# Moving the row statistics ahead of the edge scans, and all row scaling from ScalarE's copies to GpSimd

## The chip, the core and the metric

One core of a Trainium2 chip runs the whole kernel. The metric is the device time of one execution in microseconds (us), the median over the runs. Names of engines: PE is TensorE (PEld its weight loads), DVE is VectorE, ACT is ScalarE, POOL is GpSimd, SP is SyncE, which here only issues transfers.

## The reference, cut to what matters

```python
# N = 6250 nodes, D = 256, E = 100000 edges
def gnn(x):                       # x already layer-normalised
    support = x @ W.T + b                              # 6250 x 256
    messages = support[dst] * edge_weight[:, None]
    return segment_sum(messages, src, 6250)
x = x + gnn(layernorm(x))
lstm = LSTM(layernorm(x))         # one sequence of 6250 steps, hidden size 256
w = (argmax(lstm @ W_lin.T + b_lin) as 0 or 1) * lstm
inc = cumsum(w)
x = x + 2 * lstm + (inc - w) * fw_att + (inc[-1] - inc) * bw_att
```

`layernorm(x)` is (x - mean) / sqrt(var + 1e-5) over the 256 entries of a row.

## The kernel before

The 6250 rows of x lie in SBUF as 125 segments (partitions) of 50 rows each, so "tile t" of the first projection ("support", t = 0 to 49) is row t of each segment: 125 x 256. The stages, in order of time:

1. *Counts and scans.* Masks of the edges (L797) are summed by PE, and DVE scans and combines the sums (L838 to L877), with three short products on PE in between (`cnt_r`, `runs`, `ends_r`, `ends_t`). At its end it raises `base_r`. SP then copies two digits of every base into rows of the masks (L371, six copies, semaphore `digits`), and PE may start the ranks.
2. *Row statistics.* DVE takes 50 `bn_stats` (L893) and computes 1/sqrt(var + eps) of all rows (L895 to L907) into `rstd`; `scaled` tells the others.
3. *Ranks.* For each of 40 chunks of edges PE makes two products (`ranks`, L1460) and DVE reduces each from PSUM (`take_ranks`, L914). DVE then unpacks positions (L922 to L935) and spreads block numbers (L938), and PE makes eight products from them (`blocks_of`, L1467).
4. *First portion.* For k = 0 to 9 DVE builds one-hot matrices (L964, L969, L975), PE permutes the chunk (L1485), DVE copies the records (L987), and POOL adds them to a scratch in DRAM with two indirect transfers (`add_blocks`, L463), of which each step waits for those of the step before.
5. *Records.* SP loads the records (`load_records(0)`, L387), DVE unpacks them, and the gathers of support rows and the products by tile begin (POOL L492, PE L1514, DVE L1046); the second portion of 30 chunks is permuted in this stage. The second layer and the LSTM follow.

The support is made alongside stages 1 to 4. For a tile t, PE multiplies (`support(t)`, L1433) and transposes the rows of tile t + 2 (`turn_rows`, L1422); ACT copies the product from PSUM to `raw(t)` in `pr` (`copy_support`) and then the transposed rows (L578); POOL completes it (`finish_support`) and SP stores groups of four tiles (L378). `pr` holds two groups, so ACT's copy of tile 4g waits until group g - 2 is stored (`st0`). The mean is taken out by centred weights, so a tile needs only its scale `rstd` and the bias. In the kernel before, tiles 0 to 7 (`UNSCALED`) are copied plain by ACT and scaled by POOL (L470) ahead of the bias (L472); from tile 8 on ACT scales while it copies (L589) and POOL only adds the bias.

Every engine works its own program in order. PE's program places the supports by four constants: `FORE` tiles ahead of the ranks, `RANKING` among them (one in every fourth chunk), `MID` behind them, `BESIDE` in each of the ten steps of the first portion, and what is left behind those steps. POOL has the first `FORE + RANKING + MID` tiles ahead of its first `add_blocks`, then `BESIDE` behind each, then the rest. SP has, in this order: all loads of inputs, the wait for `base_r` and the six copies of digits, then for each group of four tiles a wait for `pr_r` and two stores, then the wait for the records and their load.

## Time and profile before

| | us |
|---|---|
| three runs | 1853.58, 1850.32, 1852.84 |
| median | 1852.84 |
| the profiled execution: its time | 1853.58 |
| the profiled execution: its span, first to last instruction | 1851.8 |
| busy in the span: PE, DVE, POOL | 1388.0, 1365.8, 1204.2 |
| busy in the span: PEld, ACT | 1154.8, 543.2 |
| mean granted TensorE clock | 0.885 of full speed |

The profiled execution is one of the three runs. Shares of busy time are means over stages with different limits. The stages that the change touches end about 240 us after the start.

### The profile page before, as it was taken

The page shows a single profiled execution, that of the slowest core. Times are in us where ns is not written, and L with a number is a line of the kernel's source. Part 1 is how long each engine was busy: PE and PEld are TensorE (multiplying, and loading weights), DVE is VectorE, ACT ScalarE, POOL GpSimd, SP SyncE. Part 2 cuts the span into 40 slices and gives each one's busy share as a digit, 9 for nine tenths or more (in the row PEclk, how much of TensorE's full clock was granted, in tenths as well). Part 3 has the DMA queues.
Part 4 walks back from the last instruction along what each step waited for, and adds up shares of the span by engine and source line. Part 5 has one row for each costly group of instructions (what it writes and reads, how often), then busy time and mean ns, then how long its engine had stood idle before and what let it go on. Part 6 is the DMA issues. An engine that isn't in the chain of part 4 may idle for free.

```text
span 1851.8 us, 34357 instructions
## 1 busy us (share of the span) xinstructions
PE 1388.0 (75%) x8625; PEld 1154.8 (62%) x8625; DVE 1365.8 (74%) x4146; ACT 543.2 (29%) x1869; POOL 1204.2 (65%) x1275
## 2 busy tenths in 40 slices
PE   5587744554555458998988888889889878999991
PEld 2345533443444333787777777777777668899991
DVE  7979778888888955677777777777777644566665
ACT  1112200000000000333333333333333346666660
POOL 0304867777777757777777777777777700477772
PEclk9778967777777775899999999999999999999995
DMA  8101343333333643444444444444444763333334
GB/s 210 26 23 35 50 137 76 79 79 74 80 79 74 77 61 106 128 137 141 144 138 138 139 137 139 139 136 139 138 137 137 109 124 114 113 113 112 113 101 139
DMA packets 77430, 202.26 MB, mean 109 GB/s; under 512 B 28529, under 2 KB 30790, under 8 KB 76392
## 3 DMA queue, kind: packets, MB, share of 16 engines
q0 software_dynamic: 53808, 116.85, 27.3%
q1 hardware_dynamic: 23584, 84.98, 14.2%
q8 instruction: 15, 0.25, 0.1%
q14 instruction: 23, 0.19, 0.0%
HBM read 160.49 MB, written 41.10 MB: 109 GB/s over the span
## 4 chain that ended last, share of the span: by engine, by line
PE 27%; POOL 24%; DVE 22%; issue 17%; DVEq 3%; DMA 3%; ACT 3%; SPq 0%; POOLq 0%; ACTq 0%
POOL big_a L522 22%; PE bank L1565 10%; DVE big_a L975 7%; PE bank L1485 5%; PE bank L1539 5%; PE bank L1514 4%; PE bank L1558 1%; DVEq L1049 1%; DVE big_c L1166 1%; ACT big_c L669 1%; DVE big_c L1171 1%; DVE listed L914 1%; ACT bank L662 1%; DVE stats L893 1%; PE bank L1433 1%
## 5 line engine op out<-in xcount | busy, mean ns | idle before, releaser
L522 POOL DMA_INDIRECT big_a<-support_scratch,stg_g x636 | 608.3, 956 | 207.0 <-issue 192.3
L1539 PE MATMUL bank<-big_a,big_c 128*125 128x256 f32 x1272 | 412.3, 416 | 92.0 <-issue 51.0
L1565 PE MATMUL bank<-big_c 128*128 128x125 f32 x3648 | 457.2, 277 | 26.9 <-DVE big_c L1171 23.8
L1565 PEld LDWEIGHTS bank<-big_c 128*128 128x128 f32 x3648 | 446.7, 192 | 48.7 <-issue 36.0
L1046 DVE TENSOR_TENSOR big_b<-big_b,bank 125x256 f32 x881 | 366.5, 416 | 132.0 <-PE bank L1539 82.9
L1040 DVE TENSOR_SCALAR big_c<-consts_sb,listed 128x125 f32<-128x125 f32 x881 | 318.8, 362 | 73.4 <-PE bank L1539 62.1
L1539 PEld LDWEIGHTS bank<-big_a,big_c 128*125 128x125 f32 x1272 | 202.7, 197 | 179.2 <-DVE big_c L1040 113.1
L492 POOL DMA_INDIRECT big_a<-support_scratch,stg_g x245 | 236.2, 964 | 82.2 <-issue 69.2
L1485 PE MATMUL bank<-big_a 125*128 125x192 bf16 x800 | 119.5, 332 | 214.1 <-DVE big_a L975 214.1
L1485 PEld LDWEIGHTS bank<-big_a 125*128 125x128 bf16 x800 | 100.4, 132 | 237.5 <-DVE big_a L975 229.4
L1558 PEld LDWEIGHTS bank<-xt,w_ih 128*128 128x128 f32 x1600 | 213.3, 195 | 13.8 <-ACT xt L578 1.9
L1558 PE MATMUL bank<-xt,w_ih 128*128 128x125 f32 x1600 | 214.0, 278 | 1.7 <-ACT xt L578 1.7
L604 ACT CAST stg_g<-listed 128x12 uint32 (+4 forms) x84 | 15.8, 190 | 472.4 <-PE bank L1514 387.4
L669 ACT ACTIVATE big_c<-big_c 128x125 f32<-128x125 f32 x228 | 70.4, 309 | 233.5 <-DVE big_c L1166 233.5
L1514 PE MATMUL bank<-big_a,big_c 128*125 128x256 f32 x490 | 129.0, 414 | 11.6 <-DMA big_a<-support_scratch,stg_g 9.1
L640 ACT ACTIVATE pr<-bank,gate_bias 128x125 f32<-128x125 f32 x400 | 113.3, 367 | 75.1 <-PE bank L1558 74.4
L537 POOL TENSOR_TENSOR listed<-listed 125x256 f32<-125x256 f32 x50 | 36.5, 729 | 142.7 <-DVE listed L1295 142.5
L648 ACT COPY bank<-pr 128x500 f32<-128x500 f32 x228 | 126.6, 573 | 3.2
L975 DVE TENSOR_TENSOR big_a<-big_a,bank 125x3840 bf16<-125x3840 bf16 x30 | 124.3, 4142 | 0.0
L662 ACT ACTIVATE big_c<-bank 128x250 f32<-128x250 f32 x128 | 48.3, 378 | 241.7 <-PE bank L1565 241.7
L1514 PEld LDWEIGHTS bank<-big_a,big_c 128*125 128x125 f32 x490 | 94.6, 208 | 37.0 <-issue 12.9
L463 POOL DMA_INDIRECT record_scratch<-stg_r,stg_i x60 | 95.6, 1593 | 21.5 <-issue 16.8
(226 smaller groups left out, 1658.4 us busy)
## 6 DMA issues: line engine op xcount, KB each, us to landing
pr<-gate_input_scratch SPq DMA_DIRECT2D x64, 508.0 KB, 3.4
gate_input_scratch<-pr SPq DMA_DIRECT2D x50, 508.0 KB
big_a<-support_scratch,stg_g POOLq DMA_INDIRECT x881, 2.8
out<-big_a SPq DMA_DIRECT2D x5, 1120.0 KB
support_scratch<-pr SPq DMA_DIRECT2D x12, 448.0 KB
big_b<-in_x SPq DMA_DIRECT2D x2, 1904.0 KB
big_b<-in_x SPq DMA_DIRECT2D x1, 1792.0 KB
w_ih<-in_w_ih SPq DMA_DIRECT2D x1, 1024.0 KB
```

The costliest lines, as they stand in the source:

```text
L492: pool.indirect_dma_start(out=ring[:, s, :], out_offset=None, in_=sup_d, in_offset=bass.IndirectOffsetOnAxis(ap=stg_g[:, q, j:j + 1], axis ...
L522: pool.indirect_dma_start(out=ring[:, s, :], out_offset=None, in_=sup_d, in_offset=bass.IndirectOffsetOnAxis(ap=stg_g[:, q, n:n + 1], axis ...
L640: ins = nc.scalar.activation(gate_in[q][:, 4 * x + c, 2:XW], bank[2 + x][:, c * SEGS:(c + 1) * SEGS], ACT.Identity, bias=bias[:, 4 * x + c ...
L648: nc.scalar.copy(bank[b + x][:, 0:4 * SEGS].rearrange("p (c k) -> p c k", c=4), gate_in[q][:, 4 * x:4 * x + 4, w:w + SEGS]).then_inc(seede ...
L975: V.tensor_tensor(col_v[:, q].rearrange("p c k n e -> p (c k n e)"), col_h[:, q].rearrange("p c (o n) e -> p c o (n e)", o=1).broadcast_to ...
L1040: V.tensor_scalar(oneh[:, s % HOTS, 0:SEGS], iota[:, 0:SEGS], src_of[:, ds(t, 1)], w_of[:, ds(t, 1)], ALU.is_equal, ALU.mult).then_inc(oh_ ...
L1046: V.tensor_tensor(at, at, bank[4 + s % PSR][0:SEGS, 0:D], ALU.add).then_inc(added, 1)
L1485: ins = mm(bank[q][:, 0:6 * NPOS], slot_h[:, q, c // 2, :, c % 2], col_v[:, q, c // 2, :, :, c % 2].rearrange("p k n -> p (k n)"), start=c ...
L1514: mm(bank[4 + s % PSR][0:SEGS, 0:D], oneh[:, s % HOTS, 0:SEGS], ring[:, s % RING, :], start=True, stop=True).then_inc(prod, 1)
L1539: mm(bank[4 + s % PSR][0:SEGS, 0:D], oneh[:, s % HOTS, 0:SEGS], ring[:, s, :], start=True, stop=True).then_inc(prod, 1)
L1558: ins = mm(bank[2 + x][:, c * SEGS:(c + 1) * SEGS], w_ih[:, k, g:g + P], xt[:, q, k, 0:SEGS], start=k == 0, stop=k == 1)
L1565: return mm(bank[b + x][:, c * SEGS:(c + 1) * SEGS], w_hh[:, k, g:g + P], h_s[:, q, k, :], start=False, stop=True, skip_group_check=True)
```

## The change

- The block of row statistics and the computation of `rstd` (L887 to L908) moves in DVE's program from behind the comparison of tile numbers (L885) to ahead of the scans (L836).
- `UNSCALED` goes away: ACT copies every tile plain, without waiting for `scaled`, and POOL scales every tile and adds the bias, with a semaphore between the two.
- `FORE, RANKING, MID, BESIDE` go from 8, 10, 8, 2 to 12, 10, 10, 1. With 50 tiles, 8 are left behind the first portion, where there were 4.
- On PE, six supports come ahead of the product that needs `cnt_r`, and one more between that product and the one that needs `ends_r`.

```diff
@@ -47,8 +47,7 @@
 OU = 10
 PIECES = (0, 17, 34, NB)
 STORED = 4
-FORE, RANKING, MID, BESIDE = 8, 10, 8, 2
-UNSCALED = 2 * STORED
+FORE, RANKING, MID, BESIDE = 12, 10, 10, 1
 GUESS = 0x5F3759DF
 HALVES = TIL[1] // PACE
 EPS = 1e-5
@@ -466,9 +465,8 @@
 
             def finish_support(t):
                 pool.wait_ge(raw_r, t + 1)
-                if t < UNSCALED:
-                    G.tensor_scalar(raw(t), raw(t), rstd[0:SEGS, t:t + 1], None, ALU.mult).then_inc(times_r, 1)
-                    pool.wait_ge(times_r, t + 1)
+                G.tensor_scalar(raw(t), raw(t), rstd[0:SEGS, t:t + 1], None, ALU.mult).then_inc(times_r, 1)
+                pool.wait_ge(times_r, t + 1)
                 G.tensor_tensor(raw(t), raw(t), b_gnn[0:SEGS, :], ALU.add).then_inc(pr_r, 1)
 
             pool.wait_ge(scaled, 1)
@@ -583,18 +581,12 @@
                 g = t // STORED
                 if g >= 2 and t % STORED == 0:
                     act.wait_ge(st0[g % 2], 32 * (g // 2))
-                if t < UNSCALED:
-                    nc.scalar.copy(raw(t), bank[6 + t % 2][0:SEGS, 0:D]).then_inc(raw_r, 1)
-                else:
-                    nc.scalar.activation(raw(t), bank[6 + t % 2][0:SEGS, 0:D], ACT.Copy, scale=rstd[0:SEGS, t:t + 1]
-                                         ).then_inc(raw_r, 1)
+                nc.scalar.copy(raw(t), bank[6 + t % 2][0:SEGS, 0:D]).then_inc(raw_r, 1)
 
             for t in range(2):
                 copy_transposed(t, t, xt_p, pj, xt_r, True, 4 + t)
             act.wait_ge(edges_read, 1)
             for t in range(NB):
-                if t == UNSCALED:
-                    act.wait_ge(scaled, 1)
                 copy_support(t)
                 if t + 2 < NB:
                     copy_transposed(t + 2, t % 2, xt_p, pj, xt_r, False, 4 + t % 2)
@@ -831,6 +823,28 @@
                 V.scalar_tensor_tensor(w_gnn[:, k, :], bank[7][:, 0:D], -1.0 / D, w_gnn[:, k, :], ALU.mult, ALU.add
                                        ).then_inc(centred, 1)
 
+            def rows(a):
+                return a[0:SEGS, :]
+
+            for i, loaded in enumerate(load_x):
+                dve.wait_ge(loaded, 32)
+                for b in range(PIECES[i], PIECES[i + 1]):
+                    V.bn_stats(stats[0:SEGS, b, :], x1[:, b, :])
+            link(V.memset(pause[:, 0:1], 0.0))
+            V.tensor_tensor(rows(var), stats[0:SEGS, :, 2], stats[0:SEGS, :, 5], ALU.add)
+            link(V.tensor_tensor(rows(sums), stats[0:SEGS, :, 1], stats[0:SEGS, :, 4], ALU.subtract))
+            link(V.scalar_tensor_tensor(rows(sums), rows(sums), D / 4.0, rows(sums), ALU.mult, ALU.mult))
+            link(V.tensor_tensor(rows(var), rows(var), rows(sums), ALU.add))
+            V.tensor_scalar(rows(tmp), rows(var), 1.0 / D, EPS, ALU.mult, ALU.add)
+            link(V.tensor_scalar(rows(var), rows(var), -0.5 / D, -0.5 * EPS, ALU.mult, ALU.add))
+            link(V.tensor_scalar(rows(sums).bitcast(i32), rows(tmp).bitcast(i32), 1, None, ALU.arith_shift_right))
+            link(V.tensor_scalar(rows(rstd).bitcast(i32), rows(sums).bitcast(i32), -1.0, float(GUESS), ALU.mult,
+                                 ALU.add))
+            for n in range(3):
+                link(V.tensor_tensor(rows(sums), rows(rstd), rows(rstd), ALU.mult))
+                link(V.tensor_tensor(rows(sums), rows(sums), rows(var), ALU.mult))
+                link(V.scalar_tensor_tensor(rows(rstd), rows(sums), 1.5, rows(rstd), ALU.add, ALU.mult))
+            V.memset(pause[:, 2:3], 0.0).then_inc(scaled, 1)
 
 
             dve.wait_ge(counted, 1)
@@ -883,29 +897,6 @@
                 ins = V.tensor_scalar(tile_ge[:, TFROM[p]:TFROM[p] + TIL[p]], tile_iota[:, 0:TIL[p]],
                                       ends_col[:, p:p + 1], None, ALU.is_ge)
             ins.then_inc(ge_done, 1)
-
-            def rows(a):
-                return a[0:SEGS, :]
-
-            for i, loaded in enumerate(load_x):
-                dve.wait_ge(loaded, 32)
-                for b in range(PIECES[i], PIECES[i + 1]):
-                    V.bn_stats(stats[0:SEGS, b, :], x1[:, b, :])
-            link(V.memset(pause[:, 0:1], 0.0))
-            V.tensor_tensor(rows(var), stats[0:SEGS, :, 2], stats[0:SEGS, :, 5], ALU.add)
-            link(V.tensor_tensor(rows(sums), stats[0:SEGS, :, 1], stats[0:SEGS, :, 4], ALU.subtract))
-            link(V.scalar_tensor_tensor(rows(sums), rows(sums), D / 4.0, rows(sums), ALU.mult, ALU.mult))
-            link(V.tensor_tensor(rows(var), rows(var), rows(sums), ALU.add))
-            V.tensor_scalar(rows(tmp), rows(var), 1.0 / D, EPS, ALU.mult, ALU.add)
-            link(V.tensor_scalar(rows(var), rows(var), -0.5 / D, -0.5 * EPS, ALU.mult, ALU.add))
-            link(V.tensor_scalar(rows(sums).bitcast(i32), rows(tmp).bitcast(i32), 1, None, ALU.arith_shift_right))
-            link(V.tensor_scalar(rows(rstd).bitcast(i32), rows(sums).bitcast(i32), -1.0, float(GUESS), ALU.mult,
-                                 ALU.add))
-            for n in range(3):
-                link(V.tensor_tensor(rows(sums), rows(rstd), rows(rstd), ALU.mult))
-                link(V.tensor_tensor(rows(sums), rows(sums), rows(var), ALU.mult))
-                link(V.scalar_tensor_tensor(rows(rstd), rows(sums), 1.5, rows(rstd), ALU.add, ALU.mult))
-            V.memset(pause[:, 2:3], 0.0).then_inc(scaled, 1)
 
             posf2 = [posf, part_f]
 
@@ -1439,13 +1430,15 @@
             cnt, ends = tab[:, 0, :], tab[:, 2, :]
             for t in range(2):
                 turn_rows(t)
+            for t in range(FORE // 2):
+                support(t)
             pe.wait_ge(cnt_r, 1)
             mm(bank[2][0:CHUNKS, 0:BB], earlier, cnt, start=True, stop=True)
             mm(bank[2][0:CHUNKS, P:P + BB], same, cnt, start=True, stop=True).then_inc(runs, 1)
-            support(0)
+            support(FORE // 2)
             pe.wait_ge(ends_r, 1)
             mm(bank[3][0:NB, 0:2], ends[:, 0:NB], leader, start=True, stop=True).then_inc(ends_t, 1)
-            for t in range(1, FORE - 2):
+            for t in range(FORE // 2 + 1, FORE - 2):
                 support(t)
             pe.wait_ge(ge_done, 1)
             mm(bank[2][0:1, 0:512], turn[:], tile_ge[:, 0:512], start=True, stop=True)
```

## Rows read from the trace of the kernel before

**Rows 1.** The chain of waits: start us, us, what it went through.
```profile
...
54.71 16.34 DVE stats L893 x50
75.00 0.69 DVE listed L914
...
141.37 1.00 DVE listed L922
...
206.10 3.27 DMA record_scratch<-stg_r,where_b
...
232.34 4.17 POOL pr L472 x6
237.85 2.76 DMA big_a<-record_scratch
...
```

**Rows 2.** Timeline of DVE: start us, us, instruction, [idle before <-releaser].
```profile
...
40.37 0.76 DVE L831 SCALAR_TENSOR_TENSOR w_gnn<-bank,w_gnn 128x256 f32<-128x256 f32 x2
...
79.56 0.68 DVE L914 TENSOR_REDUCE listed<-bank 125x20 f32<-125x500 f32 x1 [1.86 <-PE bank L1460]
80.16 0.67 DVE L914 TENSOR_REDUCE w_ih<-bank 125x20 f32<-125x500 f32 x1
...
85.13 0.68 DVE L914 TENSOR_REDUCE listed<-bank 125x20 f32<-125x500 f32 x1 [0.61 <-PE bank L1460]
...
```

**Rows 3.** Two stretches: busy PE, PEld, DVE, ACT, POOL; clock; DMA share; GB/s.
```profile
...
46.00:48.00 2.00, 2.00 (x8) 1.37 (x7) 1.72 (x11) 0.73 (x2) 0.00 (x0) 0.50 0.01 4
94.00:97.00 3.00, 2.84 (x9) 2.14 (x9) 1.54 (x3) 0.27 (x1) 0.00 (x0) 0.53 0.00 0
...
```

**Rows 4.** Timeline of SP's queue: issue of transfers.
```profile
...
53.83 0.86 SPq L371 DMA_DIRECT2D big_a<-xn  x1
...
57.73 0.65 SPq L371 DMA_DIRECT2D big_c<-listed  x1
82.18 16.60 SPq L378 DMA_DIRECT2D support_scratch<-pr  x6
...
```

**Rows 5.** Timeline of PE around the first ranks.
```profile
...
61.77 1.09 PE L1460 MATMUL bank<-big_a,rank_b 127*125 127x500 bf16 x2 [4.12 <-DMA big_c<-listed]
...
76.78 1.91 PE L1433 MATMUL bank<-w_gnn,xt 128*125 128x256 f32 x4
...
78.90 1.04 PE L1460 MATMUL bank<-big_a,rank_b 127*125 127x500 bf16 x2
...
83.64 1.03 PE L1433 MATMUL bank<-w_gnn,xt 128*125 128x256 f32 x4
...
```

**Rows 6.** Timeline of ACT, copy of tile 8.
```profile
...
85.42 0.47 ACT L589 ACTIVATE pr<-bank,rstd 125x256 f32<-125x256 f32 x1 [27.30 <-DMA support_scratch<-pr]
...
```

**Rows 7.** Line L470, POOL's scaling: duration ns min/median/max, first and last start.
```profile
...
L470 POOL TENSOR_SCALAR pr<-pr,rstd x8: 923/924/940, 75.3 to 87.3; 125x256 f32<-125x256 f32 x8
...
```

**Rows 8.** Timeline of POOL.
```profile
...
144.24 6.69 POOL L472 TENSOR_TENSOR pr<-pr,b_gnn 125x256 f32<-125x256 f32 x6 [0.35 <-ACT pr L589]
169.01 2.64 POOL L463 DMA_INDIRECT record_scratch<-stg_r,where_b  x1 [18.08 <-DVE stg_r L987]
...
207.31 2.00 POOL L472 TENSOR_TENSOR pr<-pr,b_gnn 125x256 f32<-125x256 f32 x2
...
```

**Rows 9.** Timeline of DVE, with POOL idle (first row) and beside POOL.
```profile
...
34.69 0.58 DVE L818 TENSOR_SCALAR w_ih<-pr 125x800 int32<-125x800 int32 x1
...
144.87 0.99 DVE L931 TENSOR_SCALAR big_a<-big_a 125x800 int32<-125x800 int32 x1
...
150.38 5.21 DVE L938 TENSOR_TENSOR big_a<-chunk_blocks,consts_sb 40x500 f32<-40x500 f32 x8
...
232.72 3.21 DVE L1022 TENSOR_TENSOR gate_bias<-bias_and_logit_columns 128x8 f32<-128x8 f32 x1
...
```

**Rows 10.** The chain of waits, second portion.
```profile
...
254.59 1.78 PE bank L1485 x20
...
266.81 3.38 PE bank L1485 x20
...
```

## The prediction

> **What bounds the kernel now.** The change touches only the first 240 us, in which edges are sorted and the first projection ("support") is made, so I read that stretch first, in the chain of waits [rows 1]. The reader is to see that it is one serial line: 50 row statistics (L893) on DVE, then the loop of ranks, whose reads by DVE (L914) run from 75.00 to 141.37, then ten portion steps, then six additions on POOL (232.34), then the load of the records, after which everything else starts. What is added here arrives whole at the end, unless another engine hides it. Next, DVE's own timeline [rows 2] gives the moved block: it runs from 54.6 to the first L914 at 75.00, so 20.4 us. The queue of SP and the timelines of PE, ACT and POOL [rows 4 to 8] show what was hidden behind it. Last come the rows in which POOL and DVE hold each other up [rows 9], because the change gives POOL more than twice the work for each tile.
>
> The sum is made against the profiled execution, 1853.58 us; the median of the three runs is 0.74 us lower, and they span 3.3 us. Within 0.2% (3.7 us) nothing can be told from no change.
>
> **1. Statistics ahead of the scans.** DVE does the same instructions, 20.4 us of them, but from 41.1 on (behind L831), when the x loads are all but in: from 46 us on the DMA engines are at 0.01 [rows 3], and the block needs its last third only 11 us after its start. So the scales are ready at 61.5, not 75.0, and L838 to L885 come 20.4 us later. Before, this block covered another chain: SP's six copies of digits, issued from 53.83 to 58.38 once base_r was there, landed at 61.77, where PE makes the first rank product [rows 4, 5], 13 us before DVE came for it. That cover is gone. Uncovered, base_r is at 53.8 + 20.4 = 74.2, the digits land at 82.2, and the first L914, about 0.7 later, starts at 82.9 instead of 75.00: +7.9.
>
> **2. Two stores end up behind base_r.** SP is in order: its wait for base_r and the six copies stand ahead of the loop of support stores. Scales at 61.5 let POOL finish tiles 0 to 3 at 68.6 and 4 to 7 at 75.4 (1.71 us a tile, below), but their first store is issued only at 74.2 + 4.6 = 78.8. ACT may copy tile 8 when that store has landed; before, this took from 82.18 to 85.42 [rows 4, 6], 3.2 us, so now 82.0. PE's order is now support(10), support(11), ranks(0): support(10) needs tile 8 copied and the transpose copied behind it, 0.8 us, so it starts at 82.9. A support with its transposes took from 76.78 to 78.90 = 2.12 us where PE had been idle, at the lower of its two clocks, and about 1.1 at the higher (83.64) [rows 5]. PE has been idle here too: 2 x 2.12, ranks(0) at 87.1, the first L914 at 87.6, +12.6 in all. Back comes part of the stall at the first support inside the loop: DVE stood 1.86 us there, and 0.61 where the clock was up [rows 2], as it should be by then: 1.3. I take **+11** at the end of the rank loop; the ends are +7 (stores no later than the digits, the supports at the high clock) and +13.
>
> **3. Supports moved between stages.** Twelve before the ranks instead of 8, 10 among them as before, 10 behind them instead of 8, one a portion step instead of two, 8 at the end instead of 4. On PE the two more behind the ranks cost about 2.2 us, under the 9 us of DVE's table work that PE waits for there (L922 at 141.37, L938 at 150.38 [rows 1, 9]): nothing; without that cover, 2.2. In a portion step PE has one support less, but the chain does not go through PE's supports there: no gain.
>
> **4. POOL scales every tile.** ACT's copy gets 0.1 us shorter, off the path. POOL pays a scale of 0.92, an addition of 0.72 and a handover; eight scales started from 75.3 to 87.3, so 12.0 / 7 = 1.71 us a tile [rows 7], against 4.17 / 6 = 0.70 for an addition alone [rows 1].
> - Portion steps: behind the second scatter POOL does 1.74 instead of 1.43 us. Before, its two additions ended at 207.31 + 2.00 = 209.31 [rows 8], just when the scatter landed (206.10 + 3.27 = 209.37, [rows 1]). There is no slack: +0.25 in about five steps that this sets, **+1.2**. Ends 0 and +4 (all ten, and as much again on DVE).
> - End of the stage: behind the last scatter were six additions, 4.17 us. Now there are nine tiles (one of the last step, eight behind): 9 x 1.71 = 15.4. SP loads the records only after the last support store, so all of it counts: **+11.2**. ACT's wait for a free half of pr does not add: tile 48 needs tiles 40 to 43 stored, some 8.5 us into this tail, and POOL reaches it at 12. Ends +10 and +13.
>
> **5. POOL against DVE.** No row shows this directly: POOL's scaling ran beside L914, which reads PSUM, and cost DVE nothing. Beside other work POOL does cost. From L931 (144.87) to L938 (150.38) DVE needed 5.5 us for four operations of about 0.6 us (L818, same shape, POOL idle) and one of 1.0, and the eight L938 5.2 for 4.8: a loss of 2.5 us beside six additions, 4.3 us of POOL work, so 0.6 us for each us of it. And the tiny L1022 took 3.21 us, as long as additions followed each other without a gap [rows 8, 9].
> - Tiles 0 to 7: POOL now works from 61.7 to about 75.4 beside the scans and tables L838 to L877; before, it stood idle there. From 64.0 on, when two long scans from PSUM are over, 11 us x 0.6 = 6.6, less what reads PSUM: **+6** on base_r, on the path. Ends 0 and +10.
> - Tiles 22 to 31: 10 x 1.64 = 16.4 us of POOL beside L930 to L975, 9.8 lost against 2.5: **+7**. Ends 0 and +14. The first scatter, 28 us behind the last rank (169.01, [rows 8]), waits for DVE as before; POOL is through some 8 us ahead of it.
>
> The Trainium skill, page "SBUF — State Buffer", section "Who interferes with whom", has it that GpSimd and VectorE share one pair of ports, and that a VectorE instruction in a two-port mode or with two SBUF inputs and a GpSimd one that reads SBUF never run side by side: the later fully blocks. L1022 agrees; L931 to L935, which lost less than half a us each, show a milder side. The rule taken word for word gives the second rival.
>
> **Sum:** 11 + 6 + 7 + 1.2 + 11.2 = 36.4. 1853.6 + 36.4 = 1890.0, on the median **1889.3 us**, 2% slower. All later stages start from the same semaphores and keep their length.
>
> **Rivals.**
> - *Little contention* (0.17): the two terms of part 5 are +1 each. 11 + 2 + 1.2 + 11.2 = 25: 1878. For it: scaling beside L914 cost nothing. Against: L1022.
> - *DVE gets in once per POOL tile* (0.18), at the handover between scale and addition. Beside tiles 1 to 7 seven table operations get through, and the remaining 7 us of the table follow at 76.9: base_r +9.6. Beside tiles 22 to 31 about ten (L930 to L969) get through at 1.71 each plus their own time: +14. 11 + 9.6 + 14 + 1.2 + 11.2 = 47: 1900. For it L1022, against it L931 to L935.
> - *TensorE's clock stays up in the rank loop* (0.08). 80 reads at 0.60 us from start to start [rows 2] are 48 of the loop's 66.4 us; the other 18 are ten stalls, nearly all of the long kind (a stretch with one had a granted clock of 0.53 [rows 3]). All of the short kind gives back 10 x 1.25 = 12, less the 1.3 counted: 1879. Against: the clock fell again and again, and three executions agree within 3.3 us.
> - *Faster* (0.03): TensorE's clock in the second portion, behind 245 us. There the 20 matmuls of L1485 are on the chain with 3.38 us, once with 1.78 [rows 10]. The kernel reaches this stage with another history of PE's work; were it high, 1.6 us come back in each of 30 steps, 48 at most. It ends on the other side when more than 22 of the 30 run high. Nothing points to it, since that portion is issued as before.
> - *The tail is hidden* (0.02): if the records' load waited for something later than POOL's tail, 11.2 fall away, with little contention 14 stay: 1867. The chain shows nothing else there.
>
> My forecast has 0.52. **Range:** 1870 to 1903, from no contention with a high clock to full blocking with the longer start. Faster 0.03, same 0.02, slower 0.95: the two largest terms that do not rest on contention give 17 us at their low ends.
>
> **What would show it.** The first L1460 at about 93 (87.1 + 6), with ACT's copy of tile 8 released by a store just ahead; L914 over at about 158; L852 to L876 and L930 to L938 longer than before on the same shapes; a tail on POOL of nine scales and nine additions, 15.4 us, and the load of records at 274 instead of 237.85; from there the same lengths. I am wrong if the tables keep their length beside POOL's scaling, if the tail is not named by the chain, or if the stages behind 240 us change theirs.

## The result, and the profile of the changed kernel

The changed kernel takes **1881.63 us** (median of 4 runs, 1879.62 to 1883.30) against 1852.87 us before (4 runs, 1850.32 to 1853.58), a ratio of **1.0157 [1.0140, 1.0175]**: 28.8 us slower. Its profiled execution took 1882.26 us with a span of 1880.4 us and a mean granted clock of 0.879, against 1853.58, 1851.8 and 0.885.

The line numbers have moved by some ten: statistics L893 to L832, read of ranks L914 to L905, first line behind them L922 to L913, one-hot matrices L964, L969, L975 to L955, L960, L966, copy of records L987 to L978, scatter L463 to L462, scale L470 to L468, bias L472 to L470, copies of digits L371 to L370, stores L378 to L377, ranks L1460 to L1453, supports L1433 to L1424.

First the chain of waits (start us, us, what), which answers to [rows 1].

```profile
...
41.17 16.34 DVE stats L832 x50
...
77.96 0.86 SPq L370
...
82.56 0.50 SPq L377
83.11 3.34 DMA support_scratch<-pr
...
157.68 1.17 POOL pr L468
...
190.08 1.90 POOL record_scratch L462
...
250.89 0.99 POOL pr L468
...
267.61 2.53 DMA big_a<-record_scratch
...
```

It is the same serial line with two new members: a store of the support (83.11) ahead of the first rank read, and POOL's scales and additions (157.68 to 190) between the ranks and the first scatter. Read off at the same marks in both traces, the difference is booked like this:

| mark (us) | before | changed | this part of the line |
|---|---|---|---|
| first rank read | 75.00 | 92.30 | +17.3 |
| end of the rank reads | 141.37 | 157.06 | -1.6 |
| first one-hot matrix (L964, L955) | 155.51 | 170.84 | -0.4 |
| first scatter issued | 169.01 | 190.08 | +5.7 |
| last scatter issued | 230.79 | 249.34 | -2.5 |
| load of the records | 237.85 | 267.61 | +11.2 |
| end of the span | 1851.8 | 1880.4 | -1.2 |

The way to the first read can be followed in the timelines of SP, ACT, PE and DVE (start us, us, instruction, [idle before <-releaser]); they answer to [rows 4, 5, 6 and 2].

```profile
...
82.56 12.06 SPq L377 DMA_DIRECT2D support_scratch<-pr  x6
...
86.53 0.37 ACT L584 COPY pr<-bank 125x256 f32<-125x256 f32 x1 [16.47 <-DMA support_scratch<-pr]
...
87.23 2.07 PE L1424 MATMUL bank<-w_gnn,xt 128*125 128x256 f32 x4 [7.44 <-ACT xt L576]
...
89.51 1.92 PE L1424 MATMUL bank<-w_gnn,xt 128*125 128x256 f32 x4
...
92.30 0.68 DVE L905 TENSOR_REDUCE listed<-bank 125x20 f32<-125x500 f32 x1 [13.45 <-PE bank L1453]
...
95.37 0.68 DVE L905 TENSOR_REDUCE listed<-bank 125x20 f32<-125x500 f32 x1 [0.61 <-PE bank L1453]
...
113.27 0.68 DVE L905 TENSOR_REDUCE listed<-bank 125x20 f32<-125x500 f32 x1 [1.86 <-PE bank L1453]
...
```

SP issues the first copy of a digit at 77.96 (the chain), the last of six is out by 82.5, and only then comes the first store (82.56). ACT has waited 16.47 us for it, PE waits for ACT (7.44 us), makes two supports at 2.07 and 1.92 us, and DVE has stood 13.45 us when it reads at 92.30. In the loop the stall at a support is 0.61 us three times (95.37, 100.84, 106.30) and 1.86 to 1.73 in the seven from 113.27 on; before it was 0.61 twice and long in the other eight. The stretch of 15 us behind the first read shows the clock (busy PE, PEld, DVE, ACT, POOL; granted clock; DMA share; GB/s), first before, then in the changed kernel: 0.97 of full speed, so nearly all of it at 2.4 GHz, where the kernel before had 0.81.

```profile
...
75.00:90.00 15.00, 11.67 (x35) 6.12 (x36) 12.28 (x21) 1.37 (x4) 14.06 (x18) 0.81 0.12 39
...
```

```profile
...
92.00:107.00 15.00, 11.14 (x40) 5.39 (x38) 12.86 (x22) 2.18 (x7) 5.71 (x8) 0.97 0.11 34
...
```

The second place is POOL ahead of the first scatter. Its timeline answers to [rows 8]:

```profile
...
170.33 5.05 POOL L470 TENSOR_TENSOR pr<-pr,b_gnn 125x256 f32<-125x256 f32 x1
...
184.47 1.79 POOL L470 TENSOR_TENSOR pr<-pr,b_gnn 125x256 f32<-125x256 f32 x1
186.25 2.82 POOL L468 TENSOR_SCALAR pr<-pr,rstd 125x256 f32<-125x256 f32 x1
...
190.08 1.90 POOL L462 DMA_INDIRECT record_scratch<-stg_r,where_b  x1 [0.20 <-issue]
...
```

An addition that takes 0.72 us alone took 5.05, a scale of 0.92 us took 2.82. DVE at the same time:

```profile
...
170.84 0.47 DVE L955 TENSOR_TENSOR big_a<-big_c,slot_iota 125x640 bf16<-125x640 bf16 x1
171.24 1.48 DVE L960 TENSOR_TENSOR big_a<-big_c,slot_iota 125x2560 bf16<-125x2560 bf16 x1
172.64 2.14 DVE L966 TENSOR_TENSOR big_a<-big_a,big_c 125x3840 bf16<-125x3840 bf16 x1
...
183.44 0.41 DVE L978 TENSOR_REDUCE stg_r<-bank 128x32 f32<-128x96 f32 x2
...
185.61 2.68 DVE L966 TENSOR_TENSOR big_a<-big_a,big_c 125x3840 bf16<-125x3840 bf16 x1
...
196.73 0.17 DVE L948 TENSOR_TENSOR where_b<-big_a,block_no 128x10 uint32<-128x10 f32 x1
...
```

L955, L960 and L966 follow one another without a gap from 170.84 to 174.78, and POOL's addition, which had begun 0.5 us ahead of them, ends 0.6 us behind them. The scale of 186.25 ends at 189.07, 0.78 behind the end of L966 (188.29). It can also go the other way: POOL's addition of 184.47 ends at 186.26, and L966, begun at 185.61 beside it, takes 2.68 us instead of 2.14. The ten tiles 22 to 31 took POOL from 157.68 to 189.89, 3.2 us a tile instead of 1.71. The first records were being copied by DVE at 183.44 (L978), 6.6 us before POOL issued the first scatter.

The third place is the portion steps. POOL's timeline before, one step and the last scatter:

```profile
...
203.48 2.32 POOL L463 DMA_INDIRECT record_scratch<-stg_r,where_b  x1 [0.88 <-DMA record_scratch<-stg_r,where_b]
...
210.23 2.28 POOL L463 DMA_INDIRECT record_scratch<-stg_r,where_b  x1 [0.91 <-DMA record_scratch<-stg_r,where_b]
...
230.79 1.55 POOL L463 DMA_INDIRECT record_scratch<-stg_r,where_b  x1 [0.30 <-issue]
...
```

and in the changed kernel, where the step before began at 209.27:

```profile
...
214.79 0.73 POOL L470 TENSOR_TENSOR pr<-pr,b_gnn 125x256 f32<-125x256 f32 x1
215.69 1.60 POOL L462 DMA_INDIRECT record_scratch<-stg_r,where_b  x1 [0.16 <-issue]
...
```

A step took 6.75 us (203.48 to 210.23) and takes 6.42 (209.27 to 215.69). Before, POOL stood idle 0.91 us between its two additions and the next scatter; now 0.16 us. The issue of a step's first transfer takes 1.60 us instead of 2.3.

POOL's timeline behind the last scatter (249.34) shows the tail, nine scales and nine additions to 266.32:

```profile
...
249.34 1.54 POOL L462 DMA_INDIRECT record_scratch<-stg_r,where_b  x1 [0.30 <-issue]
...
265.60 0.72 POOL L470 TENSOR_TENSOR pr<-pr,b_gnn 125x256 f32<-125x256 f32 x1
...
```

### The profile page after: what moved, and what is told of

It reads as the page before. It is cut to its first block, busy times and chain, and to the rows that moved or that the text cites. A ratio compares the mean times of both kernels' runs of the same rounds, so it can differ in the third digit from the quotient of the medians.

```text
span 1880.4 us, 34399 instructions
## 1 busy us (share of the span) xinstructions
PE 1401.6 (75%) x8625; PEld 1162.5 (62%) x8625; DVE 1363.4 (73%) x4146; ACT 539.5 (29%) x1869; POOL 1258.8 (67%) x1317
## 3 DMA queue, kind: packets, MB, share of 16 engines
q1 hardware_dynamic: 23584, 84.98, 13.8%
## 4 chain that ended last, share of the span: by engine, by line
PE 29%; POOL 26%; DVE 19%; issue 16%; DMA 4%; DVEq 3%; ACT 3%; SPq 0%; POOLq 0%; ACTq 0%
POOL big_a L520 17%; PE bank L1558 10%; PE bank L1532 7%; DVE big_a L966 4%; PE bank L1478 4%; PE bank L1551 3%; POOL big_a L490 3%; PE bank L1507 3%; POOL record_scratch L462 2%; DVEq L1040 2%; POOL pr L468 2%; DVE big_c L1157 1%; POOL pr L470 1%; DMA record_scratch<-stg_r,where_b 1%; ACT big_c L661 1%
## 5 line engine op out<-in xcount | busy, mean ns | idle before, releaser
L468 POOL TENSOR_SCALAR pr<-pr,rstd 125x256 f32<-125x256 f32 x50 | 62.8, 1257 | 115.9 <-DVE pause L847 59.8
L966 DVE TENSOR_TENSOR big_a<-big_a,bank 125x3840 bf16<-125x3840 bf16 x30 | 124.3, 4144 | 0.0
```

The lines of the kernel that those rows point to most:

```text
L966: V.tensor_tensor(col_v[:, q].rearrange("p c k n e -> p (c k n e)"), col_h[:, q].rearrange("p c (o n) e -> p c o (n e)", o=1).broadcast_to ...
```

## The experiments

Twelve kernels were run, each beside runs of the kernel before on the same chip; every ratio is to that kernel. Unless it says "kernel before", an edit was made on the changed kernel.

### One store ahead of the digits

```diff
+            def store_support(g):
...
+            store_support(0)
             sp.wait_ge(base_r, 1)
...
-            for g in range(-(-NB // STORED)):
+            for g in range(1, -(-NB // STORED)):
+                store_support(g)
```

> The changed kernel, but SP issues the store of support tiles 0 to 3 ahead of its wait for base_r instead of behind the six copies of digits. Theory (the store behind the digits holds ACT's copy of tile 8 and with it support(10), support(11) and the first rank product): the store lands near 72 us instead of 86.5, the two supports are done before the digits land, the first rank read starts near 86.5 instead of 92.3, and the time falls from 1881.6 by 5.7 to about 1876. Rival (the two supports only fill time in which PE would wait anyway, or what is won there is lost at POOL's backlog ahead of the first scatter): within 2 us of 1881.6.

Measured: 1877.25 us, ratio 1.0132 [1.0117, 1.0148], so 4.4 us less than the changed kernel. SP's and DVE's timelines:

```profile
...
68.98 0.75 SPq L371 DMA_DIRECT2D support_scratch<-pr  x2
...
86.67 0.68 DVE L909 TENSOR_REDUCE listed<-bank 125x20 f32<-125x500 f32 x1 [7.32 <-PE bank L1457]
...
91.14 0.68 DVE L909 TENSOR_REDUCE listed<-bank 125x20 f32<-125x500 f32 x1 [1.75 <-PE bank L1457]
...
```

The store goes out at 68.98, the digits a little later than in the changed kernel (78.25), and the first read starts at 86.67 instead of 92.30. So the store behind the digits, with the two supports that wait for it, costs 5.6 us there. The rank loop then takes 68.4 us instead of 64.8, because all its ten stalls are of the long kind (the first is 1.75 at 91.14): the stretch behind the first read has a granted clock of 0.74, where the changed kernel had 0.97. At the load of the records 1.8 us of the gain are left (265.80 against 267.61). The medians differ by 4.4, between the 5.7 of the theory and the rival's 2; where the rest comes from was not found.

```profile
...
87.00:102.00 15.00, 12.10 (x30) 6.42 (x31) 10.96 (x19) 1.49 (x4) 3.30 (x4) 0.74 0.11 34
...
```

### ACT scales again from tile 8, or from tile 42

The lines that the change took from `copy_support`, `finish_support` and ACT's loop are back, with `UNSCALED` at 8 in one kernel and at 42 in the other:

```diff
+UNSCALED = 8
...
+                if t < UNSCALED:
                     nc.scalar.copy(raw(t), bank[6 + t % 2][0:SEGS, 0:D]).then_inc(raw_r, 1)
+                else:
+                    nc.scalar.activation(raw(t), bank[6 + t % 2][0:SEGS, 0:D], ACT.Copy, scale=rstd[0:SEGS, t:t + 1]
+                                         ).then_inc(raw_r, 1)
```

> The changed kernel with the scaling undone: from tile 8 on ACT scales in its copy, POOL only adds. Statistics stay ahead of the scans and the counts stay at 12, 10, 10, 1. Theory: the first rank read stays at 92.3 (tiles 0 to 7 are scaled by POOL as before), POOL's backlog of 5.4 us ahead of the first scatter goes, the tail shrinks from 15.4 to 6.3 or at most 7.5: 1881.6 - 5.4 - 8.5 = about 1868. Rival A (the scaling costs only in the tail): about 1873. Rival B (POOL's scaling is what makes the whole change slow): about 1853.

> The changed kernel, but tiles 42 to 49, those behind the first portion, are scaled by ACT in its copy and POOL only adds the bias. Theory (POOL's tail is on the path with its full length): the tail shrinks from 15.4 us to 1.7 + 8 x 0.70 = 7.3, or to some 8.5 if ACT's copy of tile 48 must wait for a store, so the time falls by 7 to 8 us to about 1874. Rival (PE, ACT and the stores of the last tiles take nearly as long as POOL did): under 2 us.

Measured: from tile 8, 1873.28 us, ratio 1.0116 [1.0101, 1.0132], 8.4 us less than the changed kernel; from tile 42, 1876.03 us, 1.0131 [1.0116, 1.0147], 5.6 less. POOL's timeline from tile 8 on ACT, around the first scatter:

```profile
...
159.62 6.78 POOL L472 TENSOR_TENSOR pr<-pr,b_gnn 125x256 f32<-125x256 f32 x6
183.30 2.64 POOL L463 DMA_INDIRECT record_scratch<-stg_r,where_b  x1 [16.91 <-DVE stg_r L986]
...
```

POOL is done at 166.4 and waits 16.91 us for DVE's records. From the first one-hot matrix (169.81) to the first scatter it is 13.5 us, as in the kernel before, not 19.2. The records are loaded 13.7 us earlier than in the changed kernel. With only tiles from 42 on scaled by ACT, the backlog stays (first scatter at 188.1, 2.0 earlier, 0.5 of it at the first read and 1.5 in the rank loop) and the tail shrinks:

```profile
...
249.86 4.80 POOL L472 TENSOR_TENSOR pr<-pr,b_gnn 125x256 f32<-125x256 f32 x7
255.71 1.40 POOL L472 TENSOR_TENSOR pr<-pr,b_gnn 125x256 f32<-125x256 f32 x2 [1.04 <-ACT pr L589]
...
```

It ends at 257.1 instead of 266.3; 7.1 us of these 9.2 are the shorter tail. In both traces the saving at the load of the records (13.7 and 9.2 us) is larger than that of the medians (8.4 and 5.6). The profiled executions were themselves the fastest of their kernels by 5.8 and 5.9 us (1867.26, the next 1873.08; 1869.31, the next 1875.17). Only they have a trace, so where the others spent these us was not found. This matters for the reading: the theory gave 1868 and 1874, and by its median of 1873.28 the first kernel is where rival A put it (1873, the scaling costs only in the tail). That the backlog costs 5.7 us at the first scatter is shown by the traces, here and with the old counts below; that it costs as much in the median of the whole kernel is not shown.

### Old counts, POOL scaling all tiles

```diff
-FORE, RANKING, MID, BESIDE = 12, 10, 10, 1
+FORE, RANKING, MID, BESIDE = 8, 10, 8, 2
```

> The changed kernel with the counts of before, 8, 10, 8, 2, so 6 tiles behind the last scatter instead of 9, but two scaled tiles on POOL in each portion step. Theory: 5.7 us come back at the first rank read (no support needs tile 8 there), about 5 us come back ahead of the first scatter (8 tiles instead of 10), the tail is 10.3 instead of 15.4, but each of the nine portion steps gets some 1.7 us of POOL longer, +15: 1881.6 - 5.7 - 5 - 5 + 15 = about 1881. Rival (POOL has room in the portion steps): about 1866.

Measured: 1890.05 us, 1.0206 [1.0193, 1.0220], 8.4 us more than the changed kernel where 1881 had been expected and the rival gave 1866: both missed. The first read came earlier (84.9). With eight scaled tiles behind the ranks instead of ten, POOL was done at 175.4, when DVE began to copy the first records (175.36), and from the first one-hot matrix to the first scatter (176.7) it was 13.9 us, nearly the 13.5 of before: the backlog is gone, as the expectation had it. But from the first scatter to the last it took 84.1 us against 61.8 before and 59.3 in the changed kernel. That is 25 us more than in the changed kernel, where 15 had been expected. What such a step looks like is shown below by the kernel with the scaling alone, which also took 84.1 us.

### Each part alone, put into the kernel before

Statistics alone: the block L887 to L908 moves as in the change, and nothing else.

> The kernel before with one part of the change alone: the row statistics ahead of the scans. Theory (the statistics were the cover of the digits' copies; POOL's scaling of tiles 0 to 7 now runs beside DVE's tables): first rank read 7.9 us later for the lost cover and some 3 us for the tables, nothing of it comes back: 1852.6 + 11 = about 1863. Rival (the scales being ready 13.5 us sooner brings as much as the cover costs): within 2 us of 1852.6.

Measured: 1862.51 us, 1.0050 [1.0034, 1.0067]. The expectation was 1863. The first read came at 84.7, 9.7 us later than before: the first digit is copied at 76.3, 2.1 us later than the 74.2 that the prediction worked out without POOL's work, and the other 7.6 are the lost cover.

Counts alone:

```diff
-FORE, RANKING, MID, BESIDE = 8, 10, 8, 2
+FORE, RANKING, MID, BESIDE = 12, 10, 10, 1
...
+            for t in range(FORE // 2):
+                support(t)
             pe.wait_ge(cnt_r, 1)
...
-            support(0)
+            support(FORE // 2)
...
-            for t in range(1, FORE - 2):
+            for t in range(FORE // 2 + 1, FORE - 2):
```

> The kernel before with one part alone: the counts 12, 10, 10, 1 and PE's order of the first supports. Theory (support(10) and support(11) stand ahead of the first rank product and need tile 8, which waits for the first store, landed at 85.4): first rank read near 91 instead of 75, the tail has nine additions instead of six (+2.1), the portion steps a little shorter: 1852.6 + 16 = about 1868, so these four numbers cost as much as half of the whole change with no scaling and no statistics moved. Rival (the counts are harmless by themselves and cost only together with POOL's scaling): within 4 us of 1852.6.

Measured: 1878.17 us, 1.0126 [1.0106, 1.0147], so +24 instead of +16. The timelines of PE and DVE name what had been left out:

```profile
...
49.12 0.38 PE L1422 MATMUL bank<-consts_sb,big_b 125*128 125x125 f32 x2
...
49.93 0.20 DVE L851 TENSOR_SCALAR chunk_tables_i<-bank 40x50 int32<-40x50 f32 x1 [4.89 <-PE bank L1446]
...
90.96 2.07 PE L1433 MATMUL bank<-w_gnn,xt 128*125 128x256 f32 x4 [30.55 <-ACT xt L578]
...
```

PE makes six supports ahead of the product that needs `cnt_r`, and DVE waits 4.89 us for that product; the digits go out 4.8 us later than before. Then support(10) waits for the first store (30.55 us on PE), and the first read comes at 96.0. In the changed kernel the moved statistics cover those six supports: with POOL held back (below) the first digit goes out at 74.07, which is 20.2 us later than before, no more than the 20.4 us of the moved block.

Scaling alone:

```diff
-                if t < UNSCALED:
-                    G.tensor_scalar(raw(t), raw(t), rstd[0:SEGS, t:t + 1], None, ALU.mult).then_inc(times_r, 1)
-                    pool.wait_ge(times_r, t + 1)
+                G.tensor_scalar(raw(t), raw(t), rstd[0:SEGS, t:t + 1], None, ALU.mult).then_inc(times_r, 1)
+                pool.wait_ge(times_r, t + 1)
...
-                if t == UNSCALED:
-                    act.wait_ge(scaled, 1)
```

> The kernel before with one part alone: POOL scales all tiles, counts 8, 10, 8, 2. Theory (POOL is on the path in the portion steps and in the tail): portion steps some 22 us longer in sum, as with two scaled tiles a step in the run of the old counts, tail 10.3 instead of 4.2: 1852.6 + 28 = about 1881. Rival (POOL's scaling is mostly hidden and only the tail counts): about 1859.

Measured: 1884.17 us, 1.0162 [1.0144, 1.0181], +30. POOL's timeline over one step of the first portion, with two scaled tiles in it:

```profile
...
196.02 3.32 POOL L462 DMA_INDIRECT record_scratch<-stg_r,where_b  x1 [0.16 <-issue]
...
200.67 1.53 POOL L468 TENSOR_SCALAR pr<-pr,rstd 125x256 f32<-125x256 f32 x1
...
203.99 1.79 POOL L470 TENSOR_TENSOR pr<-pr,b_gnn 125x256 f32<-125x256 f32 x1
205.95 3.33 POOL L462 DMA_INDIRECT record_scratch<-stg_r,where_b  x1 [0.16 <-issue]
...
```

From scatter to scatter it is 9.9 us, against 6.75 in the kernel before (203.48 to 210.23). The two scales and two additions behind the second scatter take it from 200.67 to 205.78, 5.1 us, where two additions took 2.0 [rows 8], and the first scatter's issue takes 3.32 us on top. The first portion takes 84.1 us, 22 more than before, which is what had been expected (1881 in all). So `BESIDE` of 1 instead of 2 is what makes POOL's scaling bearable, and this is why undoing the counts made the changed kernel slower.

The three parts alone add 9, 24 and 30 us, 63 in all; together they add 29. The traces show two reasons. With one tile a step the first portion takes 24.8 us less than with two scaled ones (59.3 against 84.1). And the first read is 9.7 us late with the statistics alone and 21.0 with the counts alone, but 17.3 with everything, as the delays lie partly beside one another.

### Statistics back behind the scans

```diff
-            for i, loaded in enumerate(load_x):
...
-            V.memset(pause[:, 2:3], 0.0).then_inc(scaled, 1)
...
             ins.then_inc(ge_done, 1)
+            for i, loaded in enumerate(load_x):
...
+            V.memset(pause[:, 2:3], 0.0).then_inc(scaled, 1)
```

> The changed kernel with the row statistics back behind the comparison of tile numbers. Theory: base_r is early again and nothing of the tables is slowed, but with 12 supports ahead of the ranks the first rank product waits for the first store, now landed at 85.4, about 1 us sooner than in the changed kernel: the first rank read starts near 91 instead of 92.3 and the time stays within 3 us of 1881.6. Rival (the moved statistics cost their 11 us here too): about 1870.

Measured: 1887.96 us, 1.0183 [1.0166, 1.0200], 6.3 us more than the changed kernel, where the theory had stayed within 3; the rival's 1870 is off by 18. What the theory left out is the wait for PE's six supports: DVE stands 5.96 us for the product behind them, the first digit is copied at 60.2 (53.8 before), and the first read comes at 97.5, later than with the statistics ahead (92.3). So with the new counts, moving the statistics ahead looks like a gain: by the ratios of some 5 us, with intervals that just overlap, and by 2.1 us at the load of the records (269.76 against 267.61).

### POOL held back until the bases are there

```diff
             pool.wait_ge(scaled, 1)
+            pool.wait_ge(base_r, 1)
```

> The changed kernel, but POOL begins its first tile only when base_r is up, so that it stands idle beside DVE's tables. Theory (POOL's scaling slowed the tables by 3.7 us): SP's first copy of digits is issued near 74.3 us instead of 77.96. Tiles 0 to 3 are then complete near 81.3, their store is down near 84.6 instead of 86.5, the first rank read starts near 90.4 instead of 92.3, and the time falls by some 2 us. Rival (the tables are late for another reason, such as their waits for PE's short products): the first copy stays near 78 and the time rises by 3 us or more, since the store is later.

Measured: 1880.20 us, 1.0155 [1.0139, 1.0171]. DVE's and SP's timelines here:

```profile
...
73.37 0.67 DVE L892 CAST listed<-w_ih 40x1000 bf16<-40x1000 int32 x1
...
74.07 0.86 SPq L370 DMA_DIRECT2D big_a<-xn  x1
...
```

and DVE's in the changed kernel, for the same instruction (here L891):

```profile
...
76.85 1.08 DVE L891 CAST listed<-w_ih 40x1000 bf16<-40x1000 int32 x1
...
```

With POOL idle it takes 0.67 us and the first digit goes out at 74.07, close to the 74.2 of the prediction; beside POOL's work on its first tiles it takes 1.08 and the digit goes out at 77.96. The contention on the tables costs 3.9 us. The total changed by 1.4 us only, since POOL's first four tiles, and with them the first store, then came later (first read at 90.3).

### Ten ahead of the ranks, twelve behind

```diff
-FORE, RANKING, MID, BESIDE = 12, 10, 10, 1
+FORE, RANKING, MID, BESIDE = 10, 10, 12, 1
```

> The changed kernel with the counts 10, 10, 12, 1: supports 10 and 11 no longer stand ahead of the first rank product, two more stand behind the ranks. Theory (two limits in a row: first the store that releases tile 8, then POOL's scaled tiles ahead of the first scatter): the first rank read starts near 86.6 instead of 92.3, but POOL now has 12 scaled tiles behind the ranks instead of 10 and each takes 1.7 to 3.2 us beside DVE, so the first scatter is at 188 to 191 as against 190.1, and the time stays within 3 us of 1881.6. Rival (POOL's backlog is not what holds the first scatter; DVE's records are): the 5.7 us arrive at the end, about 1876.

Measured: 1883.65 us, 1.0167 [1.0146, 1.0189], the changed kernel's time within the intervals. The first read came at 87.1, 5.2 us earlier, and the first scatter at 190.71, no earlier at all (190.08). POOL's timeline ahead of it:

```profile
...
178.59 4.15 POOL L468 TENSOR_SCALAR pr<-pr,rstd 125x256 f32<-125x256 f32 x1
...
185.54 4.15 POOL L468 TENSOR_SCALAR pr<-pr,rstd 125x256 f32<-125x256 f32 x1
...
190.71 1.90 POOL L462 DMA_INDIRECT record_scratch<-stg_r,where_b  x1 [0.20 <-issue]
...
```

Two of its scales took 4.15 us. Of the 5.2 us won ahead of the ranks the rank loop takes 1.6 (66.4 us against 64.8) and POOL's backlog of twelve tiles behind it the rest, as the theory had it. DVE has a stall of its own here: 4.14 us for the product of block numbers, which PE makes behind its twelve supports. It is not what counts, since DVE copies the first records at 184.16 and POOL is done only at 190.5, but it shows that PE's supports behind the ranks are not free in any number.

### Two ways to fewer supports in the tail, in the kernel before

```diff
-FORE, RANKING, MID, BESIDE = 8, 10, 8, 2
+FORE, RANKING, MID, BESIDE = 8, 10, 12, 2
```

and in a second kernel 8, 5, 13, 2.

> The kernel before with MID 12 instead of 8, so that no tile is left behind the last portion step and POOL's tail is two additions instead of six. Theory (the tail is on the path, the supports behind the ranks are hidden under DVE's tables): tail 1.4 instead of 4.2, four more additions beside the tables cost DVE up to 1.7: 1852.9 - 2.8 + 0 to 1.7 = 1850 to 1852. Rival (PE's 12 supports delay the block products and with them the portion): above 1855.

> The kernel before with five supports among the ranks instead of ten and 13 behind them instead of 8. Theory (each support among the ranks stalls DVE by 1.86 us at the low clock, 0.61 at the high one, while those behind the ranks lie under DVE's tables): five stalls fewer, 3 to 9 us, less up to 2 us for POOL's additions beside the tables: about 1846. Rival (with fewer supports the clock stays low in the rank loop, and products at 0.68 us are longer than DVE's 0.60 a read): within 3 us of 1852.9 or above.

Measured, in 12 runs each beside 23 of the kernel before (1852.36 us): the first 1853.60 us, 1.0007 [0.9996, 1.0019], no faster where 1850 to 1852 had been expected; the second 1849.32 us, 0.9988 [0.9979, 0.9996], between the theory's 1846 and the rival's "within 3 us". The first shortened the tail by 2.7 us, but four more additions on POOL stood beside DVE's L938 (5.21 us in [rows 9]):

```profile
...
153.46 7.35 DVE L938 TENSOR_TENSOR big_a<-chunk_blocks,consts_sb 40x500 f32<-40x500 f32 x8
...
```

and the rank loop of that execution was 2.7 us longer. In the second, the loop has 5 supports instead of 10:

```profile
...
82.32 0.68 DVE L914 TENSOR_REDUCE listed<-bank 125x20 f32<-125x500 f32 x1 [0.18 <-PE bank L1460]
...
144.34 8.42 DVE L938 TENSOR_TENSOR big_a<-chunk_blocks,consts_sb 40x500 f32<-40x500 f32 x8
...
```

The loop shrinks from 66.4 to 61.5 us, and L938 beside POOL's additions (8.42) takes 3.2 us of that back. Its reads wait only 0.18 us for products at the lower clock, which the stretch shows (granted 0.50):

```profile
...
75.00:90.00 15.00, 12.96 (x25) 5.26 (x26) 11.69 (x19) 0.73 (x2) 13.71 (x17) 0.50 0.13 42
...
```

This is the only kernel of the study that is faster than the one before, by 0.12%, which is less than the 0.2% the prediction set as the least that counts.

## Why the prediction was right, and where it was not

The forecast was 1889.3 us, slower; the changed kernel takes 1881.6, inside the range of 1870 to 1903, 7.7 us below the forecast. Slower by over 0.2% was right. By its own steps, against +28.6 of the spans:

- **Part 1, lost cover (+7.9): right.** With the statistics moved and nothing else, the first read came 9.7 us later, of which 2.1 are tables beside POOL; 7.6 remain.
- **Part 2, stores behind the digits (+4.7 more, less 1.3 for the clock): right in kind.** It measured 5.6 (92.30 against 86.67 with the store ahead). The supports did run at the low clock (2.07, 1.92) and the first stalls in the loop were 0.61 as predicted. Three stalls were short instead of two, and the loop was 1.6 us shorter than before. 11 was predicted for parts 1 and 2, and 7.6 + 5.6 - 1.6 = 11.6 measured.
- **Part 3, supports moved between stages (nothing): right for the changed kernel, for a reason that the prediction did not give.** Six supports ahead of the product for the scans cost 4.8 us where the statistics do not stand ahead of the scans (counts alone; statistics back). The prediction spoke of the supports behind the ranks and of the portion steps, and left these out; the moved block covered them. Its cover for the two more behind the ranks held, but with two more again DVE stood 4.14 us for PE.
- **Part 4, portion steps (+1.2): wrong in sign.** First to last scatter took 59.3 us against 61.8, so -2.5. The prediction said that POOL had no slack, because its additions ended at 209.31 as the scatter landed (209.37). But the next scatter was issued only at 210.23: a scatter goes out some 0.9 us behind the landing of the one before in both traces, and POOL had been idle for 0.91. So it had about 0.7 us of slack, and its longer work fitted in (0.16 left). That a step then got shorter, 6.4 us instead of 6.75, comes with the issue of its first transfer, 1.60 us instead of 2.3; why that is so no run shows. DVE may have a part in it. Before, `where_b` (L957) took 0.85 us in two steps beside POOL's two additions, and there the scatter waited for DVE (steps of 6.91 and 7.11 us); in the changed kernel it takes 0.17 (L948, 196.73), DVE's own round takes 6.41 us without a gap, and POOL's scale ends 0.8 us behind each L966. With POOL scaling two tiles a step there was no slack at all: 9.9 us.
- **Part 4, tail (+11.2): right.** From 250.89 to 266.32 it is 15.4, against 4.17, and with ACT scaling from tile 42 the tail was 7.1 us shorter.
- **Part 5, tiles 0 to 7 (+6): right in kind, too large.** Holding POOL back measured 3.9 on the first digit, some 0.35 us for each of the 11 us of POOL's work instead of 0.6. (The estimate of 0.6 rests on rows with a loss of 0.4 to 0.5 us each, where the text has less than half a us.)
- **Part 5, tiles 22 to 31 (+7): this is the step that failed.** It put the loss on DVE and had POOL "through some 8 us ahead" of the first scatter. DVE lost nothing more than before ahead of the first one-hot matrix (13.8 us from the last rank read, 14.1 before) and 0.4 us behind it (12.6 us to the copy of the first records, 12.15 before). POOL lost the rest: 32.2 us for ten tiles for which 16.4 had been counted. It was done at 189.89, 6.5 us after DVE began to copy the first records, where the prediction had it done 8 us ahead of the scatter. From the first one-hot matrix to the first scatter that is 5.7 us more. That the size is near the predicted 7 is chance. Both ACT scaling from tile 8 and eight tiles behind the ranks instead of ten remove it from the trace, with 13.5 and 13.9 us for that stretch; in the median ACT's scaling brought 5 us less than the trace. So the two terms of part 5 came to 3.9 + 5.7 - 0.4 where 13 was predicted, and that, with the portion steps, is most of the 7.7 us.

The Trainium skill, page "SBUF — State Buffer", section "Who interferes with whom", says: "Issue order, not op shape, decides who blocks." One place in the timelines agrees: POOL's addition that began at 184.47, beside L960, ended 0.57 us behind it, and L966, the next, took 2.68 us instead of 2.14. Another does not: the addition that began at 170.33, 0.5 us ahead of L955, ended only 0.6 us behind L966, so three operations recorded with later starts went past it. What decided who went first in each case stays open. The prediction used the rule for the rival in which DVE gets in once for each POOL tile; the loss fell on POOL instead. A likely reason, which no run isolates, is that DVE had operations ready without a gap while POOL waits for a semaphore between scale and addition: where POOL's operations were additions alone, without that wait, DVE lost more (L938 took 7.35 and 8.42 us in the last two experiments, the same eight operations 6.15 in the changed kernel).

The same section has it that `tensor_reduce` never contends on trn2. The rank reads agree: L905 took 0.68 us at 92.30 while POOL scaled, and 0.68 at 97.76 with POOL idle.

Of the rivals, TensorE's clock staying up in the rank loop (1879) and little contention (1878) came nearest in time, and neither is what happened: only three stalls of ten were short, and there was contention, mostly on POOL. DVE getting in once per POOL tile (1900) is refuted by its chain of 13.8 us behind the ranks. Open is what makes executions of one kernel differ by up to 10 us (1846.62 to 1856.29 with `MID` at 12), and so how much of the last -1.2 us of the table belongs to the change.

## What to carry to other kernels

When two engines work beside one another, count the losses of both, and ask which of them has slack ahead of the next handover. Here the engine whose operations followed one another kept its time, and the one that waited between its two operations took twice as long as counted and became the later of the two. When a block moves, list what it covered at the old place and what it will cover at the new one, on every engine. Do not add the costs of single edits: here three edits cost 9 to 30 us each, and together 29. Work that is moved to an engine counts in full where nothing but that engine ends a stage: in the tail it was 15.4 us for nine tiles, the 1.71 us a tile of the rows before. An engine that finishes just as a transfer lands is not yet on the path; look at how long it then stands idle.

## What the runs showed of the hardware

- POOL beside DVE on SBUF: a 125x256 addition of 0.72 us took up to 5.05, beside three DVE operations of 4 us in all that followed one another, and a scale of 0.92 up to 4.15. The other way, DVE's operations of 40x1000 went from 0.67 to 1.08 us, and the eight of 40x500 (L938) from 5.21 beside six additions of POOL to 8.42 where more of them stood there.
- The issue of a portion step's first indirect transfer on POOL took about 1.60 us in the changed kernel, 2.3 in the kernel before, and 3.32 with two scaled tiles a step. In the steps looked at, the next scatter went out 0.86 to 0.96 us behind the landing of the one before.
- With fewer supports in the rank loop the granted clock was lower (0.50 over 75 to 90 us, where the kernel before has 0.81) and the loop still shorter, 61.5 against 66.4 us.
